# Four-layer graph network: a denser share of gathered quads computed on TensorE, and more side tiles

### Which function is being tuned?

```python
edge_index = jnp.stack([src, dst])
h = jnp.maximum(_layernorm(x), 0.0)
x = x + _L0_gnn_ref(h, ...)      # edge_weight * (h @ W)[src], summed by dst, bias, batch norm, relu, + h
h = jnp.maximum(_layernorm(x), 0.0)
x = x + _L1_gnn_ref(h, ...)      # relation layer:
    # hw = einsum('ni,rio->nro', h, weight)        8 relations
    # out = segment_sum(hw[src, edge_type_8], dst)
h = jnp.maximum(_layernorm(x), 0.0)
x = x + _L2_gnn_ref(h, ...)      # graph attention: softmax by dst of leaky(a_src + a_dst), 8 heads
h = jnp.maximum(_layernorm(x), 0.0)
x = x + _L3_gnn_ref(h, ...)      # attention with Q[dst], K[src], V[src]:
    # scores = sum(Q_t * K_s) * scale + (edge_features @ We + be); softmax by dst; @ Wo + bo
```

### What was edited?

Every eighth quad of the relation pass is a dense one instead of every ninth: 20 quads (39, 47, ... 191), so `dense_part` has eight steps for each, and the last with work is right in front of the dense quad itself. The side tiles of the relation pass lie 56 tiles apart instead of 60 (14 instead of 13). In the attention passes a side tile's rows are loaded over 14 quads instead of 16 (13 tiles instead of 11), nine or ten rows behind a quad. Since the side tiles of one list no longer stand at one distance, each sends its own column of indices to HBM, one DMA each. The addition of the edge bias `be` to the scores, one instruction ahead of the dense work before, becomes four between the last block copies of the relation table.

```diff
--- before.py
+++ after.py
@@ -79,7 +79,8 @@
 REL_BUFS = 7
 SIDE_FROM, SIDE_STEPS = 5, 16
 SIDE_ROWS = P // SIDE_STEPS
-SIDE_ATT = tuple(QUAD * (SIDE_FROM + SIDE_STEPS * (i + 1) + 1) + QUAD - 1 for i in range(11))
+ATT_SIDE_STEPS = 14
+SIDE_ATT = tuple(QUAD * (SIDE_FROM + ATT_SIDE_STEPS * (i + 1) + 1) + QUAD - 1 for i in range(13))
 SIDE_L0_FROM, SIDE_L0_LAG = 12, 4
 SIDE_L0 = tuple(QUAD * (SIDE_L0_FROM - SIDE_L0_LAG + SIDE_STEPS * i) + QUAD - 1 for i in range(9))
 OHT = 4
@@ -106,10 +107,10 @@
 NORM_PARTS = (slice(0, 4), slice(4, 11), slice(11, NB))
 SET_AT = 4
 END_AT = SET_AT + SETS + 2
-DENSE_STEP = 9
+DENSE_STEP = 8
 DENSE_FROM = END_AT + 12
 DENSE = tuple(range(DENSE_FROM + DENSE_STEP, LAST_Q - 2, DENSE_STEP))
-SIDE = tuple(t - (QUAD if t // QUAD in DENSE else 0) for t in range(32, T_REAL - 24, 60))
+SIDE = tuple(t - (QUAD if t // QUAD in DENSE else 0) for t in range(32, T_REAL - 24, 56))
 DENSE_TILES = tuple(QUAD * q + j for q in DENSE for j in range(QUAD))
 DENSE_HOTS, WORK_MASKS = 6, 2
 DENSE_PARTS = tuple(range(-(-NB * i // 5), -(-NB * (i + 1) // 5)) for i in range(5))
@@ -631,24 +632,27 @@
 
             msgs_p = msgs.rearrange("(p t) w -> p (t w)", t=TM)
 
+            side_sent = [0]
+
             def side_store(idx, tiles):
 
+                with nc.allow_non_contiguous_dma("one index of each partition, for the rows of a tile"):
+                    for i, t in enumerate(tiles):
+                        sp.dma_start(side_all[i].rearrange("(p o) -> p o", o=1), idx[:, t:t + 1]).then_inc(side_idx, 16)
+                side_sent[0] += 16 * len(tiles)
+
+            def side_load(tiles):
+
                 k = len(tiles)
-                with nc.allow_non_contiguous_dma("one index of each partition, for the rows of a tile"):
-                    sp.dma_start(side_all[0:k, :].rearrange("i p -> p i"), idx[:, tiles[0]:tiles[-1] + 1:tiles[1] - tiles[0]])\
-                        .then_inc(side_idx, 16)
-
-            def side_load(tiles, n):
-
-                k = len(tiles)
-                sp.wait_ge(side_idx, 32 * n + 16)
+                sp.wait_ge(side_idx, side_sent[0])
                 sp.dma_start(side_rows[0:k, :], side_all[0:k, :]).then_inc(side_idx, 16)
-
-            def side_indices(idx, tiles, n):
+                side_sent[0] += 16
+
+            def side_indices(idx, tiles):
 
                 side_store(idx, tiles)
-                side_load(tiles, n)
-                sp.wait_ge(side_idx, 32 * n + 32)
+                side_load(tiles)
+                sp.wait_ge(side_idx, side_sent[0])
 
             def load_turned(n, table, ring):
 
@@ -664,19 +668,18 @@
                     if q == SIDE_FROM:
                         for i in range(TABS):
                             sp.wait_ge(tab_out[i], 16 * tab_at[m][i])
-                    i, k = divmod(q - SIDE_FROM, SIDE_STEPS)
+                    i, k = divmod(q - SIDE_FROM, ATT_SIDE_STEPS)
                     if 0 <= i < len(SIDE_ATT):
                         if k == 0:
                             sp.wait_ge(beside_out[i % 2], 16 * (at[i % 2] + i // 2))
-                        if k % 2 == 0:
-                            _, rows = nc.values_load_multi_w_load_instructions(
-                                side_rows[i:i + 1, SIDE_ROWS * k:SIDE_ROWS * (k + 2)], engines=[ENG.SP], min_val=0,
-                                max_val=NB * P - 1,
-                                skip_runtime_bounds_check_because="the indices point to rows of the table")
-                        for j in range(SIDE_ROWS):
-                            row = SIDE_ROWS * k + j
+                        for row in range(P * k // ATT_SIDE_STEPS, P * (k + 1) // ATT_SIDE_STEPS):
+                            if row % BODY == 0:
+                                _, rows = nc.values_load_multi_w_load_instructions(
+                                    side_rows[i:i + 1, row:row + BODY], engines=[ENG.SP], min_val=0,
+                                    max_val=NB * P - 1,
+                                    skip_runtime_bounds_check_because="the indices point to rows of the table")
                             sp.dma_start(beside[row:row + 1, i % 2, 0:width],
-                                         table[bass.ds(rows[SIDE_ROWS * (k % 2) + j], 1), :]).then_inc(beside_in[i % 2], 16)
+                                         table[bass.ds(rows[row % BODY], 1), :]).then_inc(beside_in[i % 2], 16)
                     if 0 <= i - 1 < len(SIDE_ATT) and k == 0:
                         t = SIDE_ATT[i - 1]
                         sp.wait_ge(beside_in[(i - 1) % 2], 16 * P * (at[(i - 1) % 2] + (i - 1) // 2 + 1))
@@ -733,9 +736,9 @@
                     sp.wait_ge(tail_out, 32)
                     side_store(idx_a, SIDE_L0)
                 if i == 4:
-                    side_load(SIDE_L0, 0)
+                    side_load(SIDE_L0)
                 if i == 7:
-                    sp.wait_ge(side_idx, 32)
+                    sp.wait_ge(side_idx, side_sent[0])
                 if q < NQ_A:
                     scatter_beside(q)
                 sp.wait_ge(oht_rdy, i + 1)
@@ -763,7 +766,7 @@
                     sp.wait_ge(msgs_done, 1)
                 load_half(h * HALF, h % RING)
 
-            side_indices(idx_b, SIDE, 1)
+            side_indices(idx_b, SIDE)
 
             for b in range(NB):
                 sp.wait_ge(h_out, NB + b + 1)
@@ -795,7 +798,7 @@
             for k in keys:
                 load_keys(k)
 
-            side_indices(idx_a, SIDE_ATT, 2)
+            side_indices(idx_a, SIDE_ATT)
 
             for i, bs in enumerate(GAT_STORES):
                 sp.wait_ge(h_out, 2 * NB + bs.stop)
@@ -2172,6 +2175,10 @@
                 row_scales(at_ln[1] + i + 1, bs)
             for b in range(made, NB):
                 block_out(1, b, rel_out)
+                i = b - made
+                if i < 4:
+                    ts = slice(i * (T // 4), (i + 1) * (T // 4))
+                    V.tensor_tensor(sc_t[:, ts, :], sc_t[:, ts, :], rep(be[:], T // 4), ALU.add)
             def widen(m):
                 k = min(QUAD, BODIES - QUAD * m)
                 V.tensor_copy(scan_in[m % 2][:, 0:k, :].rearrange("p a (t h) -> p (a t) h", h=HEADS),
@@ -2218,7 +2225,6 @@
                 dve.wait_ge(tile_ends, i + 1)
                 V.tensor_copy(to, spare_bank[0:HEADS, 0:to.shape[1]]).then_inc(ends_copied, 1)
             set_links()
-            V.tensor_tensor(sc_t, sc_t, rep(be[:], T), ALU.add)
             def dense_quad(k):
 
                 q, at = DENSE[k], QUAD * (DENSE[k] % QUADS)
```

### What did one profiled run look like?

The page is one execution under the profiler, slowest core; times in us unless marked ns, Lnnn a source line. Parts: engine busy times, 40 slices in busy tenths (PEclk is TensorE's granted clock), DMA queues, the critical chain, the costliest instruction groups (busy, mean ns, idle before and its releaser), DMA issues. The chain is left out here.

```text
span 4473.0 us, 81819 instructions
## 1 busy us (share of the span) xinstructions
PE 3259.0 (73%) x18711; PEld 2707.3 (61%) x18711; DVE 2550.4 (57%) x6675; ACT 1506.1 (34%) x3935; POOL 3089.0 (69%) x3183
## 2 busy tenths in 40 slices
PE   5775544555956488888876888987986777777777
PEld 5765444545953356665656776876874666566665
DVE  8863333333743355455544555555556777777777
ACT  3221111110005334444443444444434444444442
POOL 1657777777723777777767777777763777777773
PEclk7577766777977699999976667567576888887888
DMA  4444367337933122222234444444433555555553
GB/s 132 184 127 137 134 120 120 135 131 248 377 126 142 50 62 62 62 60 61 62 73 109 112 110 113 112 110 114 111 92 110 161 158 164 157 163 165 159 162 89
DMA packets 288248, 567.87 MB, mean 127 GB/s; under 512 B 86169, under 2 KB 109627, under 8 KB 286590
## 3 DMA queue, kind: packets, MB, share of 16 engines
q0 software_dynamic: 114704, 268.05, 22.6%
q1 hardware_dynamic: 162708, 277.50, 19.9%
q10 hardware_dynamic: 10378, 17.13, 1.1%
HBM read 410.30 MB, written 150.02 MB: 125 GB/s over the span
## 5 line engine op out<-in xcount | busy, mean ns | idle before, releaser
L905 POOL DMA_INDIRECT msgs<-work,idx_a x797 | 766.6, 962 | 280.9 <-issue 232.1
L921 POOL DMA_INDIRECT work<-rel_table,idx_b x721 | 705.5, 979 | 357.5 <-issue 352.9
L936 POOL DMA_INDIRECT work<-kv_table,idx_a x795 | 764.1, 961 | 263.6 <-issue 259.4
L936 POOL DMA_INDIRECT work<-gat_table,idx_a x795 | 758.2, 954 | 260.3 <-issue 259.0
L1012 ACT ACTIVATE arena<-iota,dst_local 128x128 f32<-128x128 f32 x1616 | 513.9, 389 | 531.6 <-PE banks L1270 519.3
L1283 PE MATMUL banks<-work,arena 128*128 128x136 f32 x3232 | 647.6, 362 | 35.2 <-DVE work L1731 28.5
L1283 PEld LDWEIGHTS banks<-work,arena 128*128 128x128 f32 x3232 | 582.3, 261 | 104.0 <-issue 89.7
L1456 PE MATMUL banks<-nodes,work 128*128 x1616 | 320.5, 361 | 343.7 <-ACT work L1093 343.6
L1456 PEld LDWEIGHTS banks<-nodes,work 128*128 128x128 f32 x1616 | 281.9, 262 | 388.4 <-issue 388.1
L1141 ACT ACTIVATE arena<-iota,dst_local 128x128 f32<-128x128 f32 x808 | 257.4, 390 | 484.4 <-PE banks L1551 478.7
L1270 PE MATMUL banks<-nil 128*128 128x272 bf16 x1616 | 415.5, 349 | 0.0
(11 more groups left out here) (368 smaller groups left out, 5766.2 us busy)
## 6 DMA issues: line engine op xcount, KB each, us to landing
work<-msgs SPq DMA_DIRECT2D x105, 516.0 KB, 6.4
attr<-turned_all SPq DMA_DIRECT2D x204, 256.0 KB
turned_all<-work SPq DMA_DIRECT2D x202, 256.0 KB
w_rel<-turned_all SPq DMA_DIRECT2D x200, 256.0 KB
bn<-rel_table SPq DMA_DIRECT2D x1664, 0.5 KB
bn<-gat_table SPq DMA_DIRECT2D x1408, 0.5 KB
bn<-kv_table SPq DMA_DIRECT2D x1408, 1.0 KB
msgs<-bn SPq DMA_DIRECT2D x1152, 0.5 KB
```

Source lines behind the costliest of these rows:

```text
L905: nc.gpsimd.indirect_dma_start(msgs_all, bass.IndirectOffsetOnAxis(ap=idx_a[:, t:t + 1], axis=0), msg_ring[:, t % SPAN, :], None).then_inc ...
L921: nc.gpsimd.indirect_dma_start(row_ring[:, t % SPAN, :], None, rel_table, bass.IndirectOffsetOnAxis(ap=idx_b[:, t:t + 1], axis=0)).then_in ...
L936: nc.gpsimd.indirect_dma_start(ring[:, t % SPAN, :], None, table, bass.IndirectOffsetOnAxis(ap=idx_a[:, t:t + 1], axis=0)).then_inc(quad_d ...
```

### How fast was the old version?

| | us |
|---|---|
| median of three runs | 4464.51 (4463.62 to 4466.17) |
| the profiled execution | 4475.0 |
| its span in the profile | 4473.0 |
| PE busy | 3259.0 (73%) |
| DVE busy | 2550.4 (57%) |
| ACT busy | 1506.1 (34%) |
| POOL busy | 3089.0 (69%) |

### What was predicted before the run?

It took SyncE's side-tile loading and key issue, with the dense loop's turn, to bound the relation pass: 4464.5 + 45 lost + 1 for bias adds - 5 in the attention passes = 4506 us, range 4482 to 4522.

### Faster or slower?

Slower: a run takes 1.6% more time than it did.

The changed kernel takes 4530.41 us (median of four runs, 4528.41 to 4551.68) against 4465.34 for the kernel before beside it: a ratio of 1.0155, 95% interval 1.0124 to 1.0186. It is slower by about 65 us. The forecast was 4506 us, 4482 to 4522: slower, as said, but by more than the range allowed.

A forecast was written before the change was run, and what follows sets the result against it.

The forecast's parts named there:

- The saved gathers are hidden: Relation pass: nine gathers dropped, worth about 11.5 us by GpSimd alone, but two other chains have hardly more room.
- A turn does not get shorter when it loses a quad: Relation pass: the dense loop needs about 37.4 us a turn, where eight quads of gathers take only 34.4.
- What paces the end: Relation pass: SyncE issues the last dense quad's keys at 2312 us, so that quad is set at about 2353, not 2295.
- The drain behind the last dense quad: End of relation pass: eleven quads drain in perhaps 25 us; next layer's first gather moves from 2345 to about 2390 us.
- The attention passes: Two later passes: two gathers fewer in each, together about 5 us gained.
- Base and range: Whole kernel: 45 us lost, added to a base of 4464.5 us; range 4482 to 4522 us.
- the 1 us allowed for the moved additions: Relation table's block copies: bias adds between them cost 1 us.

### Why was the prediction right in its direction and too small in its size?

The main cause: in the relation pass, one turn of dense work (all that TensorE and VectorE do to compute the rows of one dense quad, between the quads that are only summed) needs 39.0 us, also when it replaces every eighth quad instead of every ninth, while the gathers of eight quads take 34.9 (28 tiles less the share of side tiles, 27.4 gathers of 1.273 us, GpSimd's pace before between 1600 and 2250 us). Before, a turn had the time of nine quads, (2295.3 - 1612.5) / 17 = 40.2 us, and 39.0 fitted in. Twenty turns of 39.0 us put the last dense quad at 2359.4 us instead of 2295.3, and the next layer's first gather at 2400.4 instead of 2344.9. With the denser quads alone put into the kernel before it took 4535.8 us against 4473.7 (ratio 1.0138, 1.0120 to 1.0155; the whole change 1.0155, 1.0124 to 1.0186); with everything of the change except the denser quads and the closer relation side tiles it took 4470.8 (0.9992, 0.9982 to 1.0001). Two kernels with the denser quads, thirteen side tiles (whose 128 rows SyncE loads one by one) and keys in time differ in the length of the turn: with the full turn the time was 1.0138 of the kernel before, with a third of the wide products left out 0.9985. They differ in the attention passes, too, which by the 0.9992 is worth nothing that can be measured.

So the forecast had the direction and the kind of loss right, and three of its steps wrong: it took the keys that SyncE issues, not the turn, as what sets the last dense quad, and priced the turn at 37.4 us, where 39.0 were measured; it counted 5 us of gain in the attention passes, where none came; and it put positions read from one execution on a base 10 us shorter than it.

- **The saved gathers are hidden: right.** The forecast said that nine gathers fewer in the relation pass would not count, since two other chains had hardly more room. GpSimd, which had waited 4.6 us for TensorE to free ring places, waited 69.8 us.
- **A turn does not get shorter when it loses a quad: right, and mis-sized.** The forecast took 37.4 us, one of the two shortest turns in the trace of before (the other is 36.8; the mean 40.2), as what the loop needs, against 34.4 us for the gathers of eight quads, where its own 1.28 us a gather gives 35.1 and the measured pace 34.9. The mean of the changed kernel is 39.0 (turns of about 38 and about 40 us alternate). Of these, 5.1 us are TensorE's waits for VectorE: 3.18 for the first mask after the last one-hot product, 0.91 for the first one-hot, and 0.98 for the copy of the finished quad, which had been hidden by the quad now taken out. Without these waits the turn would take about 33.9 us, an estimate, and fit. A turn with 25 of its 75 wide products left out, with its keys in time, took 34.2 us, so TensorE's work is part of the chain and not only VectorE's.
- **What paces the end: the wrong chain was put first.** The forecast derived the last dense quad, 2353 us, from the keys (the edges' indices of one dense quad) that SyncE issues by its own position among the side tiles. In the changed kernel the last key went out at 2298.8 us, not at 2312: the pass began 4.5 us earlier, and a side tile took SyncE 66.2 us up to there instead of 66.8. VectorE waited for keys only before the first two turns, 17.6 and 2.3 us. The turn itself set the end, 6 us later than forecast. With the denser quads alone and SyncE's side tiles done 69 us earlier than the last copy, the turn was still 38.9 us. SyncE's 38.1 us per eight quads is a limit just behind: with a third of the wide products left out, keys were late in 12 of 20 turns and the mean turn was still 38.3 us, 4522.0 us in all; with the keys asked for earlier as well, TensorE waited 74.4 us for the side tiles, which lie 56 tiles apart, the mean turn was 38.2 us and it took 4509.4; with the side tiles 60 apart again it took 4462.7, 0.9985 of before (0.9976 to 0.9995). So the forecast was right that SyncE has no room, and the closer side tiles alone cost 47 us once the turn is short. What they would cost beside 18 dense quads, no run shows. With the keys asked for earlier and the full turn it took 4529.8 (1.0124, 1.0107 to 1.0141), too close to the changed kernel's 1.0155 to say what the late first keys cost.
- **The drain behind the last dense quad: mis-sized by 4 us.** Forecast 2353 to 2390, 37 us; it was 41.0 (2359.4 to 2400.4). These two steps make the next layer start 10 us later than forecast, in its own positions.
- **The attention passes: this step failed.** The forecast counted 5 us for two gathers fewer in each. The first attention pass's gathers spanned 999.4 us before and 1000.2 after, the second's 1005.2 and 1005.3. SyncE, which between 2450 and 3380 us had waited 168 us for places and for finished quads, now waited 54 us, 42 of them after 3325 us, when its side tiles were nearly through. TensorE began to wait for what SyncE also issues there, the turned one-hots, as its waits between 2450 and 3380 us show, first the kernel before and then the one after:

```profile
PE banks L1263 <- DVE arena L2288: 70.6, 59, 2.5
PE banks L1320 <- DVE arena L1700: 37.1, 35, 2.5
```

```profile
PE banks L1266 <- DMA w_rel<-turned_all: 45.8, 37, 3.0
PE banks L1266 <- DVE arena L2294: 25.7, 20, 2.6
PE banks L1266 <- DMA attr<-turned_all: 23.3, 18, 2.8
```

  And SyncE's own timeline after shows two successive side tiles placed 70.4 us apart, with its row loads back to back between them:

```profile
2699.72 0.50 SPq L688 DMA_DIRECT2D work<-bn  x1
...
2770.15 0.50 SPq L688 DMA_DIRECT2D work<-bn  x1
```

  The 55 gathers beside them take 55 x 1.257 = 69.1 us at the pace of before. So SyncE became the one that is waited for; that it ate just these 5 us is read from the traces, and no kernel was run that relieved it alone. With the denser quads alone, so with the old attention passes, the first pass's gathers spanned 998.9 us; with the new attention passes and the old relation pass, 1000.9. The Trainium skill, Perfetto Trace Analysis, section "What 'DMA-bound' means", describes this kind of limit: an issuing engine's track solid with DMA slices is bound by issuing, not by the data's movement. The trace agrees in that SyncE, and not the DMA engines, has no time left: between 2700 and 2770 us they are at 0.42 of theirs. But its track is not solid DMA: 128 row loads of 0.228 us and 14 loads of one-hots of 0.354 us are 34 of the 70 us, and eight index loads of 1.23 us, the register work before each row and the steps from one instruction to the next take the rest.
- **Base and range.** The forecast added 45 us to 4464.5, the median, but read its positions from one profiled execution of the kernel before that had run at 4475.0. They are thus some 10 us late for that base. That execution held one gather of 6.75 us where 0.94 is usual, and its relation pass took 943.2 us; with the denser quads and the closer side tiles taken out again, and no such gather, it took 938.0, so the gather may be some 5 of the 10 us. Where the others lie stays open. They hardly lie ahead of the relation pass: it began at 1401.7 us, and at 1400.0 to 1406.0 in the six experiments. The 1397.2 of the changed kernel is the early one, and as the five experiments with the moved bias additions are among those at 1400.0 to 1406.0, it is not these additions that made it early; they did not show either way. 6 us of the last dense quad, 4 of the drain, 5 of the attention passes and 10 of the base, less the 1 us allowed for the moved additions, make 24, the whole miss from 4506 to 4530.

### What carries over to other kernels?

When one engine's work is moved to another, look for the loop that the receiving engines run, measure its turn in the trace as a mean and not at its best, and compare it with the new allowance; here 39.0 us against 34.9, twenty times. A step taken out of a loop saves nothing if it only filled a wait for another engine, and it may expose the wait (0.98 us a turn). And when several helpers are scaled together, each can stand within 1 us of being the bound: the gain came back only after all three, the turn, the keys and the side tiles, had been given room.

### What was not expected of the hardware?

A single gather of GpSimd can take seven times its median (6.75 us against 0.94 in the relation pass before, 6.74 us in one of the experiments), so that the difference of two single traces is uncertain by that much. SyncE's row loads of 0.225 us, with the index loads and the register work around them, cost 66.4 us for 128 rows in the relation pass after ((2324.2 - 1461.1) / 13), 0.52 us a row: more than twice the duration shown for the DMA instruction alone.
